# A conditioned transformer block: new order of the projection, and a residual stage with roots on ScalarE and the bias in PSUM

**Profile.** One profiled execution on the slowest core, in us unless ns is written; L12 is line 12 of the kernel. 1 busy time (PEld: TensorE's weight loads), 2 busy tenths in 40 slices (PEclk: granted clock), 3 DMA queues, 4 the chain that ended last, 5 costly groups with the idle time before them and its releaser, 6 DMA issues.

```text
span 467.7 us, 11206 instructions
## 1 busy us (share of the span) xinstructions
PE 300.5 (64%) x4161; PEld 207.9 (44%) x4161; DVE 337.2 (72%) x1136; ACT 256.4 (55%) x576; POOL 139.3 (30%) x132
## 2 busy tenths in 40 slices
PE   5798999777064555647999896530017977898300
PEld 4454555463032444535767675430014655676300
DVE  0038589898999797763656555989987867687884
ACT  1222333223266857767999984754244566657734
POOL 2000719281546636640000002411010246462400
PEclk9788666557577888765999999965557999899855
DMA  4538210000100111110222342100000000000033
GB/s 113 139 91 201 75 45 2 1 1 1 26 25 1 27 25 25 38 39 23 66 75 70 103 124 84 38 1 0 1 0 0 2 1 1 1 1 0 1 91 90
DMA packets 34978, 19.27 MB, mean 41 GB/s; under 512 B 3473, under 2 KB 34098, under 8 KB 34930
## 3 DMA queue, kind: packets, MB, share of 16 engines
q1 hardware_dynamic: 34592, 18.49, 15.4%
q10 hardware_dynamic: 338, 0.15, 0.1%
HBM read 11.98 MB, written 6.65 MB: 40 GB/s over the span
## 4 chain that ended last, share of the span: by engine, by line
issue 29%; DVE 23%; PE 15%; POOL 13%; SPq 7%; DMA 6%; ACT 5%; DVEq 0%; ACTq 0%; POOLq 0%
PE ps L1762 6%; DMA Vb<-v_scratch 4%; PE ps L1772 2%; DMA x_st<-in_x_dram 2%; POOL QK L682 2%; ACT X L896 2%; PE ps L1749 2%; SPq L507 2%; POOL Pb L682 1%; POOL UP L662 1%; DVE R L1342 1%; PE ps L1581 1%; POOL X L631 1%; POOL QK L731 1%; POOL QK L726 1%
## 5 line engine op out<-in xcount | busy, mean ns | idle before, releaser
L861 ACT ACTIVATE Pb<-ps 128x1024 f32<-128x1024 f32 x64 | 61.9, 1022 | 6.2 <-PE ps L1749 5.7
L771 ACT ACTIVATE hsT<-ps 128x32 f32<-128x32 f32 x128 | 25.2, 197 | 69.0 <-PE ps L1581 69.0
L1677 PE MATMUL ps<-ident,UP 128*128 128x128 f32 x64 | 13.6, 355 | 64.6 <-issue 35.8
L1581 PE MATMUL ps<-hsT,wh_sb 128*32 128x32 f32 x1016 | 40.5, 234 | 6.1 <-ACT hsT L771 3.5
L716 POOL TENSOR_TENSOR QK<-QK,ada 128x512 f32<-128x512 f32 x8 | 11.8, 1478 | 98.8 <-DVE QK L1327 98.7
L1581 PEld LDWEIGHTS ps<-hsT,wh_sb 128*32 128x32 f32 x1016 | 24.6, 128 | 36.3 <-ACT hsT L771 34.8
L1677 PEld LDWEIGHTS ps<-ident,UP 128*128 128x128 f32 x64 | 9.6, 183 | 69.6 <-issue 44.6
L1221 DVE COPY x_st<-ps 128x512 f32<-128x512 f32 x32 | 22.1, 692 | 24.1 <-PE ps L1762 24.1
L1762 PE MATMUL ps<-Pb,Vb 128*32 128x128 f32 x1024 | 36.3, 285 | 3.9 <-DMA Vb<-v_scratch 3.3
L1700 PE MATMUL ps<-wqkv_sb,uT 128*128 128x384 f32 x64 | 30.2, 609 | 12.5 <-ACT uT L795 10.3
L1830 PEld LDWEIGHTS ps<-w_sb,Pb 128*128 128x128 f32 x256 | 31.3, 192 | 6.7 <-issue 6.7
(11 more groups left out here) (259 smaller groups left out, 814.1 us busy)
## 6 DMA issues: line engine op xcount, KB each, us to landing
v_scratch<-Vaug SPq DMA_DIRECT2D x16, 144.0 KB, 2.5
Vb<-v_scratch SPq DMA_DIRECT2D x32, 72.0 KB, 2.1
x_st<-in_x_dram SPq DMA_DIRECT2D x32, 64.0 KB, 2.4
X<-in_x_dram SPq DMA_DIRECT2D x16, 128.0 KB, 3.6
o_scratch<-ob SPq DMA_DIRECT2D x32, 64.0 KB, 2.1
out_dram<-X SPq DMA_DIRECT2D x16, 128.0 KB, 2.5
ada<-ada_scratch SPq DMA_DIRECT2D x4, 384.0 KB, 5.6
U<-o_scratch SPq DMA_DIRECT2D x8, 128.0 KB, 2.7
```

Of the source, the lines that this page charges most:

```text
L771: A.activation(hsT[par][:, s * N:(s + 1) * N], ps[:, par, s * N:(s + 1) * N], ACT.Tanh).then_inc(h_ready, 1)
L861: A.activation(Pb[par][:, 2 * hf:2 * hf + 2, :, :].rearrange("p g j q -> p (g j q)"), ps[:, bank:bank + 2, :].rearrange("p g c -> p (g c)" ...
L1581: ins = mm(ps[c:c + 32, par, s * N:(s + 1) * N], wh_sb[:, c:c + 32], rhs, start=False, stop=s == STEPS - 1, skip_group_check=True)
L1677: ins = turn(ps[:, bank, k * P:(k + 1) * P], UP[par][:, k, 0:D], ident[:, :])
```

**Old kernel.**

| what | value |
|---|---|
| median of 3 runs | 467.58 us |
| the profiled execution's own time, and its span | 469.46 us, 467.7 us |
| PE, PEld busy | 300.5 us (64%), 207.9 us (44%) |
| DVE busy | 337.2 us (72%), 1136 instructions |
| ACT busy | 256.4 us (55%), 576 instructions |
| POOL busy | 139.3 us (30%), 132 instructions |
| mean granted TensorE clock | 0.78 |

**Computes.**

```python
# x: (32, 128, 128) f32, cond: (32, 128) f32; 16 heads of 8, FF = 512
x = x + rnn(x, cond)                       # h = tanh(h @ Wh + x_t @ Wx + b): 128 serial steps
# then x + L1(x, cond):
norm(v)    = sqrt(sum(v * v)).clip(1e-7)
logmap0(x) = arctanh(clip(norm(x))) * x / norm(x)
expmap0(v) = tanh(norm(v)) * v / norm(v)
plin(x, w, b) = expmap0(logmap0(x) @ w + b)
mobius_add(x, y) = ((1 + 2*xy + y2) * x + (1 - x2) * y) / (1 + 2*xy + x2*y2)   # xy, x2, y2: row sums

ada = cond @ w_ada + b_ada                 # shifts, scales, gates of both halves
xm  = expmap0(layer_norm(logmap0(x)) * (1 + sc_msa) + sh_msa)
q, k, v = (to_heads(plin(xm, w, b)) for w, b in qkv)          # norms by head
out = from_heads(expmap0(softmax(qt @ kt.T / sqrt(8)) @ vt))
x   = mobius_add(x, expmap0(g_msa * logmap0(plin(out, w_o, b_o))))
xm  = expmap0(layer_norm(logmap0(x)) * (1 + sc_mlp) + sh_mlp)
ff  = plin(plin(xm, w_f1, b_f1), w_f2, b_f2)
return mobius_add(x, expmap0(g_mlp * logmap0(ff)))
```

**Modification.** In the projection: TensorE transposes the first two groups within and right after the last steps of the recurrence and forms the first products ahead of the Gram matrix of w_f1; ScalarE makes the first float16 part of q one group later in its queue, and that of k behind the next squares; VectorE drops the floor under the squared norms and folds two scalings; the clip factors of the third-last pair of groups move from the recurrence into the projection, woven in. All loops there are unrolled.

In the residual stage: the bias of w_o is added in PSUM by a product of `first_row` and `bo`; the gate reads PSUM on VectorE, not a copy on GpSimd; ScalarE forms the row sums of squares of the gated value with its accumulator; each `rsqrt` of the chains becomes a root on ScalarE and a reciprocal on VectorE; and the queues of VectorE and ScalarE get a new order, in which a chain runs up to its next root (`until`).

```diff
+def until(steps):
+    for mark in steps:
+        if mark:
+            return
...
-        def log_norm(E, row, exponent, mantissa, chain):
+        def log_norm(E, row, exponent, mantissa, chain, rooted=None):
-            yield from rsqrt(E, row(9), row(0), row(6), row(7), chain)
-            yield from link(E.tensor_tensor(row(1), row(0), row(9), ALU.mult))
+            if rooted is None:
...
+            else:
+                yield True
+                rooted()
+                add(E.reciprocal(row(9), row(1)))
...
# GpSimd
-            def gated(v):
-                pool.wait_ge(p_done, v + 1)
-                G.tensor_tensor(by_tile(cols(GA, v, GW)), by_tile(PA[v % 2]), ada_unit(2, v), ALU.mult).then_inc(ga_ready, 1)
-            for v in range(UNITS):
-                gated(v)
...
# ScalarE, projection
+            def project(j, par):
+                if j > 0:
+                    first_part(j - 1, 1 - par, 0)
+                squares_qkv(j, par)
+                if j + 1 < GROUPS:
+                    copy_uT(j + 1, 1 - par, 1 - par, uT_ps, qkv_ps, TILES * j, uT_copied)
+                if j > 0:
+                    first_part(j - 1, 1 - par, 1)
+                else:
+                    copy_gram()
+                if j > 1:
+                    copy_d(j - 2, 2)
+                roots(j)
+                if j > 1:
+                    copy_d(j - 2, 3)
+                if j > 0:
+                    copy_d(j - 1, 0)
+                    copy_d(j - 1, 1)
...
# ScalarE, residual stage
-                act.wait_ge(p_done, v + 1)
-                act.wait_ge(r3_done, nn(v - 1))
+                act.wait_ge(ga_ready, v + 1)
                 for t in range(TILES):
                     at = slice(t * D, (t + 1) * D)
-                    ins = A.activation(SQ3[par][:, 0, at], PA[par][:, at], ACT.Square, accum_out=R3[:, 0, ...])
+                    ins = A.activation(SQ3[par][:, 0, at], ps[:, 6 + par, at], ACT.Square, accum_out=R3[:, 0, ...])
                 ins.then_inc(sqp_ready, 1)
-                act.wait_ge(ga_ready, v + 1)
-                A.activation(SQ3[par][:, 1, :], cols(GA, v, GW), ACT.Square).then_inc(sqg_ready, 1)
+                for t in range(TILES):
+                    ins = A.activation(SQ3[par][:, 1, at], GA[:, ...], ACT.Square, accum_out=R3[:, 1, ...])
+                ins.then_inc(sqg_ready, 1)
+            def root_norms(n):
+                act.wait_ge(na_sq, n)
+                A.activation(S2[:, 2:4, :], S2[:, 0:2, :], ACT.Sqrt).then_inc(na_root, 1)
...
             copy_oT(5)
-            sums(4)
+            root_norms(1)
             tanh(1)
             copy_oT(6)
-            sums(5)
+            sums(4)
+            root_xn(1)
             copy_oT(7)
-            sums(6)
             residual(0)
             residual(1)
-            sums(7)
...
+            root_var(1)
+            sums(5)
...
# VectorE, projection
-                yield from hd.link(V.reduce_sum(tot, hs.rearrange("p (a h) -> p a h", h=H), AX.X))
-                V.tensor_scalar(HS[:, :], HS[:, :], EPS2, None, ALU.max).then_inc(hs_ready, 1)
+                V.reduce_sum(tot, hs.rearrange("p (a h) -> p a h", h=H), AX.X).then_inc(hs_ready, 1)
...
-                hd.add(V.tensor_scalar(rh, rh, 1.0 / CLIP, None, ALU.mult))
-                yield from hd.link(V.tensor_scalar(rt, rt, 1.0 / CLIP, 1.0, ALU.mult, ALU.max))
-                yield from hd.link(V.tensor_scalar(rt, rt, 1.0 / BETA_UP, None, ALU.mult))
+                yield from hd.link(V.tensor_scalar(rt, rt, 1.0, 1.0 / BETA_UP, ALU.max, ALU.mult))
...
-            chain = norm_pair(GROUPS // 2 - 1)
-            weave(chain, project(0, 0), 3)
-            weave(chain, project(1, 1), 3)
-            run(chain)
-            chain = clip_pair(GROUPS // 2 - 2)
-            weave(chain, project(2, 0), 2)
+            late = both(late_clip, norm_pair(GROUPS // 2 - 1))
+            weave(late, project(0, 0), 2)
+            weave(late, project(1, 1), 3)
+            chain = both(clip_pair(GROUPS // 2 - 2), late)
+            weave(chain, project(2, 0), 3)
...
# VectorE, residual stage
-            def product_out(v):
-                V.tensor_tensor(tiles(PA[v % 2]), tiles(ps[:, 1 + v % 2, :]), rows4(bo[:, :]), ALU.add).then_inc(p_done, 1)
+            def gate(v):
                 dve.wait_ge(wo_ps, v + 1)
+                V.tensor_tensor(by_tile(cols(GA, v, GW)), by_tile(ps[:, 6 + v % 2, :]), ada_unit(2, v), ALU.mult).then_inc(ga_ready, 1)
...
-                dve.wait_ge(sqg_ready, v + 1)
-                V.reduce_sum(R3[:, 1:3, TILES * v:TILES * (v + 1)], SQ3[v % 2][:, 1:3, :].rearrange(...), AX.X).then_inc(r3_done, 1)
+                V.reduce_sum(R3[:, 2, TILES * v:TILES * (v + 1)], tiles(SQ3[v % 2][:, 2, :]), AX.X).then_inc(r3_done, 1)
...
+            chain = first_chain(0)
+            until(chain)
+            gate(5)
+            until(chain)
+            update_products(4)
+            until(chain)
+            update_sum(4)
+            square_sums(4)
+            until(chain)
+            new_x(0)
+            run(chain)
+            new_x(1)
...
# TensorE
+                    if last and s in product_at:
+                        u_transpose(0, 0, product_at[s])
...
-            w1_products()
+            for k in range(TILES):
+                u_transpose(1, 1, k)
...
+            products(0, 0, (0,))
+            pe.wait_ge(x1_added, GROUPS)
+            products(0, 0, (1, 2, 3))
+            w1_products()
+            project(0, 0)
...
                 for k in range(TILES):
-                    ins = mm(ps[:, 1 + par, k * D:(k + 1) * D], oT[par][:, ...], wo_sb[:, :], start=True, stop=True)
+                    mm(ps[:, 6 + par, k * D:(k + 1) * D], first_row[:, :], bo[:, :], start=True, stop=False)
+                    ins = mm(ps[:, 6 + par, k * D:(k + 1) * D], oT[par][:, ...], wo_sb[:, :], start=False, stop=True)
```

More of the change, by code:

```diff
@@ L336, in build @@
         um_ready = sem("um_ready")
+        na_sq, na_root = sem("na_sq"), sem("na_root")
+        xn_sq, xn_root = sem("xn_sq"), sem("xn_root")
+        var_sq, var_root = sem("var_sq"), sem("var_root")
+        us_sq, us_root = sem("us_sq"), sem("us_root")
         chain_clip3 = sem("chain_clip3")
@@ L463, in ln_coefficients @@
             E.scalar_tensor_tensor(LB[:, at], LA[:, at], -1.0, mean, ALU.mult, ALU.mult).then_inc(ready, 1)
-        def log_norm(E, row, exponent, mantissa, chain):
+        def log_norm(E, row, exponent, mantissa, chain, rooted=None):
             link, add = chain.link, chain.add
-            yield from rsqrt(E, row(9), row(0), row(6), row(7), chain)
-            yield from link(E.tensor_tensor(row(1), row(0), row(9), ALU.mult))
+            if rooted is None:
+                yield from rsqrt(E, row(9), row(0), row(6), row(7), chain)
+                yield from link(E.tensor_tensor(row(1), row(0), row(9), ALU.mult))
+            else:
+                yield True
+                rooted()
+                add(E.reciprocal(row(9), row(1)))
             yield from link(E.tensor_scalar(row(8), row(1), EPS, MAXT, ALU.max, ALU.min))
@@ L698, in _ @@
             project(1, 1, 1)
+            project(2, 0, 2)
             for u in range(2):
                 modulate(GROUPS - 2 + u, u, u0_last, u + 1)
-            for j in range(2, GROUPS - 2):
+            for j in range(3, GROUPS - 2):
                 project(j, j % 2, j // 2 + 1)
@@ L808, in project, with roots, first_part @@
                     A.activation(SQT[:, :, k, :], Tq[par][:, :, k, :], ACT.Square).then_inc(sqt_done, 1)
-                if not last:
-                    copy_uT(j + 1, 1 - par, 1 - par, uT_ps, qkv_ps, TILES * j, uT_copied)
-                lag, lag2 = (not (isinstance(j, int) and j < n) for n in (1, 2))
-                if lag2:
+            def roots(j):
+                act.wait_ge(hs_ready, j + 1)
+                A.activation(HR[:, :], HS[:, :], ACT.Sqrt, scale=1.0 / CLIP ** 2).then_inc(hr_sqrt, 1)
+            def first_part(j, par, i):
+                if i:
+                    act.wait_ge(fk_ready, j + 1)
+                else:
+                    act.wait_ge(f_ready, j + 1)
+                    act.wait_ge(d_ps, nn(TILES * (j - 1)))
+                A.activation(QK12[par][i][:, :, 0, :], heads(par, i), ACT.Copy).then_inc(q1_done, 1)
+            def project(j, par):
[3 more added lines that the diff above has]
+                if j + 1 < GROUPS:
+                    copy_uT(j + 1, 1 - par, 1 - par, uT_ps, qkv_ps, TILES * j, uT_copied)
+                if j > 0:
+                    first_part(j - 1, 1 - par, 1)
+                else:
+                    copy_gram()
+                if j > 1:
                     copy_d(j - 2, 2)
+                roots(j)
+                if j > 1:
                     copy_d(j - 2, 3)
-                act.wait_ge(hs_ready, j + 1)
-                A.activation(HR[:, :], HS[:, :], ACT.Sqrt).then_inc(hr_sqrt, 1)
-                if lag:
+                if j > 0:
```

(177 more changed lines are left out.)

115 lines of the change are left out of this document (48 added, 67 removed).

**Outcome.** New time over old: 0.9719, so faster.

The kernel takes 455.13 us (median of 4 runs, 452.99 to 456.17) beside 468.11 us for the kernel before in the same comparison: a ratio of 0.9719, 95% interval 0.9682 to 0.9756, so 13.0 us less. The forecast was 451.5 us, 16 us less.

What follows compares the result with a forecast made beforehand. VectorE's work and the gaps in its order were taken to set both stages. Projection 6 us, residual stage 4 + 8 + 1 - 5 = 8 us, earlier first hidden unit 2 us: 467.6 - 16 = 451.5 us, between 443 and 461.

Steps and rivals of the forecast that it cites:

- 4 for the reduction: Residual stage: the two-part reduction at 1203 ns falls to a one-part one of about half, 4 us in all.
- 1 for the gate: Residual stage: the gate leaves GpSimd, which gives 1 us once.
- What bounds it: VectorE in both stages: Projection and residual stage: VectorE's own work, and the gaps in its order, set both stages.
- The projection, 6 us net: Projection: floor pass, small rescalings and Gram matrix work leave, against the woven-in clip chain; a net 6 us.
- small instructions left out: Projection: the 264 ns floor pass and two of three small rescalings leave each of eight groups, 5.5 us in all.
- the Gram matrix off the head: Head of the projection: the work on the Gram matrix leaves it, put at 3 us.
- the clip chain moved into the projection: Projection: the clip chain woven in from the recurrence counts against the gains, some 3 us.
- ScalarE's squares delay the first chain by 5 us: Residual stage: squares and accumulator reads make a unit about 4.5 us over 3.1; four units, first chain 5 us later.
- The roots, 12 us off VectorE, a third of it hidden: Residual chains: twelve roots of about 2 us leave; 12 us net, a third hidden behind TensorE; 8 us in the sum.
- The first hidden unit no longer waits, 2 us: Residual stage: the first hidden unit no longer waits for work of the later ones, a further 2 us.
- The way to the other side: ScalarE's one queue delays every chain link, eight round trips of 2 us or more; about 474 us; slower by over 1%: 0.05.

**Why the prediction was right in the sum, and where its steps were wrong.**

The kernel became 13.0 us faster (468.1 to 455.1 us, ratio 0.9719, interval 0.9682 to 0.9756); 16 us were forecast, 451.5 us, in a range of 443 to 461. Two causes carry it. The larger is in the residual stage: the reciprocal roots leave VectorE. With the order of the queues as it was, this step takes the kernel from 466.7 to 461.1 us, 5.6 us; in the new order the kernel takes 471.5 us without it, 16.3 us more, and more than before the change. The other is in the projection, where the last sum of x and h and the first products start some 7 us earlier: the projection's part alone takes 464.0 us, and with one clip chain put back ahead of that sum 467.7 us, against 468.3 to 468.7 us before the change.

Step by step, the four parts are: the projection 4.7 us, the data path of the residual stage (bias in PSUM, gate on VectorE, accumulators) 2.0 us, the roots 5.6 us, the new order 0.9 us. The runs they are taken from have intervals of 1.5 to 3 us to either side, so the last of them cannot be told from nothing. The forecast had 6, 0 (4 for the reduction and 1 for the gate, less 5 for ScalarE's squares), 8 and 2 us. So three gains were put too high and the one price far too high, and that the sum came within 3 us is in part luck: the errors went both ways.

**What bounds it: VectorE in both stages.** Right in the main for the residual stage, wrong for the projection. The prediction read one window of the projection, 156 to 164 us, in which VectorE was busy 7.78 of 8 us. Another window of the same trace shows it busy 5.58 us, less than ScalarE (6.06):

```profile
180.00:188.00 8.00, 4.44 (x27) 2.77 (x27) 5.58 (x13) 6.06 (x11) 4.35 (x4) 0.93 0.03 6
```

With the projection's part in place but the clip chain back in the recurrence VectorE had 4.7 us less work, and the kernel gained 0.6 us; VectorE's waits for ScalarE's squares grew from 7.0 to 11.2 us. In the residual stage too VectorE does not set the pace of the first units after the change: a unit comes every 2.8 us while its own four passes need 2.4 us, and it waits for the round of squares and copy on ScalarE and products on TensorE.

**The projection, 6 us net.** Measured alone: 4.7 us (464.0 against 468.7 us). The size is near, the terms were not. The forecast counted 5.5 us for small instructions left out, 3 us for the Gram matrix off the head, and 3 us as the price of the clip chain moved into the projection. The small instructions gave next to nothing: with the chain back they, the early transposes and ScalarE's new order gave 0.6 us together, with an interval (ratio 0.9948 to 1.001) that takes in zero. And the moved chain was no price but a condition of the gain: before, its links of 0.17 us took about 1 us each behind passes of GpSimd, and the last sum waited for it until 105.8 us; after, the sum runs at 98.6 us. The failed step is the one that read the chain as work to be paid for, not as a thing that the last sum waits for. The chain is not the whole gain either. Before, the copy of the first transposed group ended only at 104.2 us, behind the work on the Gram matrix, so with the chain moved and all else as it was the products could have started some 2 us earlier at most, not 7; the Gram matrix and the transposes are needed for the rest (argued from the trace; that kernel was not run). Of the 7.3 us by which the first product comes earlier (106.5 to 99.2 us), 4.7 us are left at the last product of the projection (193.5 to 188.8 us).

Beside a pass of GpSimd, links of 0.17 us took 1.13, 1.00 and 1.12 us and ended with the pass, while two reductions beside such a pass took 1.28 us, 0.6 us each from start to start, as elsewhere. By the Trainium skill (SBUF — State Buffer, Who interferes with whom) VectorE and GpSimd share one port pair of SBUF as an exclusive lock; a `tensor_scalar` in a two-port mode and an instruction with two inputs in SBUF can contend for it, a reduction on trn2 never does. The trace agrees.

**ScalarE's squares delay the first chain by 5 us.** Wrong; this was the mis-sized price. The forecast added the durations of a square (296 ns) and of its accumulator read (186 ns) to 4.5 us a unit. In the trace the pairs overlap: four squares with reads take 1.0 us from PSUM and 1.2 us from SBUF from start to start, a unit with its copy 2.67 us, under the 2.9 us in which VectorE went from unit to unit before. The first chain starts 15.6 us after the first product of its stage, before the change 14.6 us: 1.0 us, not 5. The shorter reduction was sized well (1203 to 665 ns, 4.3 us over eight units), but in the first four units its gain goes into waiting, as said above. The whole data path (bias in PSUM, gate on VectorE, accumulators, the shorter reduction) alone gave 2.0 us (466.7 us, ratio 0.9955, interval 0.9924 to 0.9986).

The trace of after has these starts (ScalarE, a square, its read, the next square):

```profile
283.98 0.28 ACT L913 ACTIVATE QK<-ps 128x128 f32<-128x128 f32 x1 [2.38 <-DVE QK L1402]
284.15 0.19 ACT L913 ACTIVATION_READ_ACCUMULATOR QK<-ps 128x1 f32 x1
284.24 0.27 ACT L913 ACTIVATE QK<-ps 128x128 f32<-128x128 f32 x1
```

A square of 0.28 us is followed by its read after 0.17 us, and the read of 0.19 us by the next square after 0.09 us: overlaps of 0.11 and 0.10 us. By the Trainium skill (ScalarE: Activation LUTs, What ACT_TABLE_LOAD costs) "Back-to-back ACTIVATEs overlap by ≈ 93 ns". The trace agrees, for the accumulator reads too.

**The roots, 12 us off VectorE, a third of it hidden.** Right in mechanism; the 8 us forecast were too high for the old order and too low for the new one. The row behind it, nine links with the longest at 315 ns, was the mean of a group in which a link had stood beside GpSimd (one took 1.25 us); with nothing beside it a call 16 columns wide takes 1.70 us, not 2. In the old order the same roots on ScalarE take 14.7 us off VectorE (329.3 to 314.6 us busy) and give 5.6 us (466.7 to 461.1 us). Up to the coefficients of the second half 12.0 us come in (85.5 to 73.5 us from the first product of the stage), and 5.9 us are given back between there and the end (92.5 to 98.4 us). In the new order no pass stands between the links, so a call costs its 1.70 us in full, while a root on ScalarE takes 0.48 us from the instruction ahead of it to the one behind where ScalarE is free: 14.6 us for twelve calls by this estimate, and 16.3 us measured, of the 17.9 us by which VectorE's busy time differs. The other side of this is that the new order is no gain by itself. With the roots on VectorE and the projection as before it would take about 476 us (471.5 and the projection's 4.7, an estimate), against 466.7 us in the old order.

**The first hidden unit no longer waits, 2 us.** It starts 16.5 us earlier in its stage (45.3 against 61.8 us), 6.2 us of it in the old order too (55.6 us) and the rest by the new order. Yet beside the roots the order is worth about 1 us, 2 us forecast: 460.2 us with it, 461.1 us without it, a difference within the intervals. What it wins for the first half it takes from the second, whose coefficients come after 80.9 us instead of 73.5 us in the old order. From the first copy of uT for the hidden layers to the end the old order takes 116.3 us, the new one 126.7 us. The waits of TensorE in the hidden layers show the bill, first after the change (326 to 424 us), then in the old order with the same roots (343 to 437 us): who waits for whom, total, times, longest.

```profile
PE ps L1941 <- ACT uT L983: 20.1, 6, 6.4
```

```profile
PE ps L1890 <- ACT uT L958: 13.0, 6, 6.4
```

And VectorE stands idle ahead of the second chain in the new order, for the first quadratic product and for a root of the hidden layer that is queued on ScalarE behind the copies of the first unit and the squares of another:

```profile
DVE Tq L1465 <- PE ps L1941: 5.0, 1, 5.0
DVE RV L1480 <- ACT RV L994: 4.4, 1, 4.4
```

**The way to the other side** was ScalarE's queue: eight round trips of 2 us or more. It did not happen in the residual chains: VectorE's waits for their roots and tanh between 281 and 364 us are 2.1 us in all, the longest 1.8 us, though five table loads of 1283 ns run there and one did in the same stretch of work before. One such wait did come outside of them, the 4.4 us for a root of the hidden layer shown above.

**What to carry to other kernels.**

A short chain of small instructions is priced by what waits behind it in its queue and by what its neighbour engine runs beside it, not by its busy time: here 11 small instructions, some 2 us of work, kept a sum waiting for 6.5 us, and taking them away from there was worth about 4 us of the kernel's time. Whether an engine sets a whole stage is read from several windows, not from its busiest: one stretch of the projection had VectorE busy 97%, another 70%. Before a root or another short function is moved to an engine with a table, count how many links of the chain it replaces and whether large passes stand between them; where the chain ran by itself nearly all of the freed work came through (16.3 of 17.9 us), where it was mixed with passes somewhat over a third did (5.6 of 14.7 us). An order that starts one half of a pipeline early is worth only what the other half does not lose: look at the start of both halves and at the end.

**What the runs showed of the hardware that was not expected.**

- VectorE's instructions of 8 columns (0.17 us) took 0.89 to 1.13 us when they came up while GpSimd was in a pass of 1.04 to 1.28 us, and a link that came up just ahead of a pass took 0.17 us; reductions were not stretched.
- An accumulated square of 128 columns costs ScalarE 0.25 to 0.29 us from start to start, though its two records add up to 0.47 to 0.55 us.
- A root by way of ScalarE, from the start of the instruction before it to the start of the one behind it on VectorE, took 0.48 us where ScalarE was free and no table load was due, against 1.70 us for nine instructions on VectorE.
- In the kernel before the first tanh after the exponentials ran with no table load; in the changed kernel each change between tanh and root cost one load of 1283 ns.
